# Banks shared in turns by two attention engines, and filler products ahead of the first exponentials

**Profiler page.** How to read it: one execution, slowest core, us unless ns; L and a number is a source line. 1 busy time by engine, 2 the same in 40 slices (tenths; PEclk the granted TensorE clock), 3 DMA queues, 4 the chain that set the end, 5 groups by cost and what they waited for, 6 DMA issues and landing times.

```text
span 497.4 us, 5579 instructions
## 1 busy us (share of the span) xinstructions
PE 403.3 (81%) x1936; PEld 216.7 (44%) x1936; DVE 306.8 (62%) x563; ACT 252.1 (51%) x495; POOL 79.7 (16%) x53
## 2 busy tenths in 40 slices
PE   3789998955787597757497887887999999999992
PEld 2576898424755287453121221232224444444341
DVE  5668886599658788454977777674024654373333
ACT  3755453697325567321157777766662334334330
POOL 6023450000024776200800000000000000000000
PEclk9999999975788899996759999998899999999997
DMA  7914000000000600065045000000011011101200
GB/s 248 248 42 160 10 1 0 1 0 1 1 0 1 170 0 2 1 171 83 1 128 128 2 1 3 2 2 1 2 64 43 1 50 36 43 22 42 64 0 21
DMA packets 24209, 22.31 MB, mean 45 GB/s; under 512 B 9151, under 2 KB 18885, under 8 KB 24181
## 3 DMA queue, kind: packets, MB, share of 16 engines
q1 hardware_dynamic: 23256, 20.94, 15.6%
q10 hardware_dynamic: 925, 1.02, 1.1%
HBM read 18.12 MB, written 3.70 MB: 44 GB/s over the span
## 4 chain that ended last, share of the span: by engine, by line
PE 56%; DVE 21%; ACT 9%; issue 5%; POOL 4%; DMA 3%; SPq 1%; ACTq 0%; DVEq 0%; POOLq 0%
PE ps L1083 12%; PE ps L1097 10%; PE ps L994 6%; PE ps L982 4%; DVE nm L1464 4%; PE ps L912 4%; ACT reg L727 3%; PE ps L875 3%; POOL reg L439 3%; PE ps L903 2%; PE ps L969 2%; PE ps L801 2%; DVE xn L1186 2%; PE ps L882 2%; PE ps L840 2%
## 5 line engine op out<-in xcount | busy, mean ns | idle before, releaser
L1464 DVE TENSOR_REDUCE nm<-ps 128x2 f32<-128x1024 f32 x64 | 75.0, 1218 | 19.8 <-PE ps L969 19.8
L727 ACT ACTIVATE reg<-ps 128x512 f32<-128x512 f32 x128 | 69.1, 592 | 29.1 <-PE ps L982 29.0
L1532 DVE TENSOR_TENSOR reg<-reg,ffnT 128x512 f32<-128x512 f32 x64 | 43.0, 691 | 55.8 <-ACT reg L709 41.2
L709 ACT ACTIVATE reg<-ps,cols 128x512 f32<-128x512 f32 x64 | 43.6, 688 | 54.6 <-PE ps L1083 54.6
L1083 PE MATMUL ps<-xT,wreg 128*128 128x512 f32 x128 | 62.7, 616 | 0.0
L1097 PE MATMUL ps<-reg,wreg 128*128 128x512 f32 x128 | 57.8, 594 | 0.0
L982 PE MATMUL ps<-prep,Kst 50*128 50x512 bf16 x128 | 37.3, 411 | 14.4 <-ACT reg L727 11.9
L420 POOL TENSOR_TENSOR reg<-reg,sr 128x1232 f32<-128x1232 f32 x16 | 35.9, 2248 | 39.1 <-DVE sr L1254 30.3
L912 PE MATMUL ps<-vreg,reg 128*128 128x128 f32 x320 | 38.1, 275 | 0.0
L912 PEld LDWEIGHTS ps<-vreg,reg 128*128 128x128 f32 x320 | 36.8, 192 | 0.2 <-issue 0.2
L1097 PEld LDWEIGHTS ps<-reg,wreg 128*128 128x128 f32 x128 | 23.9, 190 | 29.7 <-issue 28.5
(11 more groups left out here) (192 smaller groups left out, 564.4 us busy)
## 6 DMA issues: line engine op xcount, KB each, us to landing
ffnT<-probs_d SPq DMA_DIRECT2D x16, 256.0 KB, 3.2
wreg<-in_L_ffn_w SPq DMA_DIRECT2D x1, 2048.0 KB, 8.8
qk_stacks<-reg SPq DMA_DIRECT2D x8, 192.0 KB, 2.9
prep<-qk_stacks SPq DMA_DIRECT2D x8, 192.0 KB, 4.1
wreg<-in_L_xattn_w_q SPq DMA_DIRECT2D x2, 512.0 KB, 7.4
wreg<-in_L_xattn_w_k SPq DMA_DIRECT2D x2, 512.0 KB, 8.5
wreg<-in_L_xattn_w_v SPq DMA_DIRECT2D x2, 512.0 KB, 7.9
wreg<-in_L_xattn_w_o SPq DMA_DIRECT2D x2, 512.0 KB, 8.3
```

Of the source, the lines that this page charges most:

```text
L709: act.activation(hT[:, y % 2, c, :], ps[:, 2 + n % 2, :], ACT.Relu, bias=cols[:, y % E * EC + c:y % E * EC + c + 1]).then_inc(m_relu, 1)
L727: act.activation(Eb[:, n % NE, :], ps[:, 4 + n % 2, :], ACT.Exp, scale=SH ** -0.5).then_inc(a_exp, 1)
L1464: dve.tensor_reduce(nm[:, it % 2, 2 * p:2 * p + 2, t], ps[:, 2 * (a % 2):2 * (a % 2) + 2, :], AX.X, ALU.max, negate=True).then_inc(a_max, 1)
L1532: dve.tensor_tensor(hT[:, y % 2, c, :], hT[:, y % 2, c, :], pbc[:, y % PB], ALU.mult).then_inc(m_scaled, 1)
```

**Old kernel.**

- time, median of 3: 501.33 us (501.27 to 504.92)
- the profiled execution, its own time: 499.22 us
- its span: 497.4 us
- mean granted TensorE clock: 0.922
- TensorE (PE) busy: 403.3 us, 81%
- VectorE (DVE) busy: 306.8 us, 62%
- ScalarE (ACT) busy: 252.1 us, 51%
- GpSimd (POOL) busy: 79.7 us, 16%

**Computes.**

```python
q, k, v = split(x @ wqkv.T + bqkv)           # x: 2 x 512 x 128
scores = einsum('bhqd,bhkd->bhqk', q, k) / sqrt(8)
attn = softmax(scores, axis=-1)
ctx = einsum('bhqk,bhkd->bhqd', attn, v)
x = layernorm(x + ctx @ wo.T + bo)
probs = softmax(x @ gate_w + gate_b)
h = relu(einsum('bsd,edf->bsef', x, w1) + b1)
moe_out = einsum('bse,bsed->bsd', probs, einsum('bsef,efd->bsed', h, w2) + b2)
x = layernorm(x + moe_out)
```

**Change tried.** PSUM banks are given out in two rings. What TensorE hands to ScalarE (shifted scores, turned maxima, and the first batch's turned attention output and turned normed tokens) takes banks 4, 5 and 7 in turn: three instead of two for the shifted scores. What it hands to VectorE (max scores, and the turned outputs of the quads and the first output projection) takes the pairs of banks 0-1 and 2-3 in turn. A slot waits until the slot three (or two) places before it in its ring was read. TensorE's order in a step changes from max, shifted, shifted, max, shifted, shifted, values to shifted, max, shifted, shifted, values, max, shifted, with the turns between them. ScalarE copies turned maxima at the end of a step rather than inside the next. In the steps -5 to -1, ahead of the first exponentials, TensorE also forms after each pair of max scores one 128x256 float32 product of the identity into bank 4 or 5, which nothing reads.

```diff
+        SLOTS_E = []
+        for step in range(-3, GROUPS):
+            if step >= 0:
+                SLOTS_E += [("scores", 4 * step), ("scores", 4 * step + 1)]
+            SLOTS_E += [{20: ("turn", 0), 24: ("x1", 0)}[step]] if step in (20, 24) else []
+            if step >= 0:
+                SLOTS_E += [("scores", 4 * step + 2), ("scores", 4 * step + 3)]
+            if step % 4 == 1 and (step + 3) // 4 < B * QUADS:
+                SLOTS_E.append(("max", (step + 3) // 4))
+        SLOTS_M = []
+        for step in range(-LEAD, GROUPS - LEAD):
+            SLOTS_M.append(("scores", 2 * (step + LEAD)))
+            if step >= 6 and step % 4 == 2:
+                SLOTS_M.append(("pv", step // 4 - 1))
+            if step == 21:
+                SLOTS_M.append(("wo", 0))
+            SLOTS_M.append(("scores", 2 * (step + LEAD) + 1))
+        LAST_PV = max(n for kind, n in SLOTS_M if kind == "pv")
+
+        def e_i(kind, n):
+            return SLOTS_E.index((kind, n))
+
+        def e_bank(kind, n):
+            return (4, 5, 7)[e_i(kind, n) % 3]
+
+        def m_i(kind, n):
+            return SLOTS_M.index((kind, n))
+
+        def m_bank(kind, n):
+            return 2 * (m_i(kind, n) % 2)
...
+            def exponential(n):
+                act.wait_ge(a_s2, e_i("scores", n) + 1)
+                if n >= NE:
+                    act.wait_ge(a_pv, n // 4 - 1)
+                act.activation(Eb[:, n % NE, :], ps[:, e_bank("scores", n), :], ACT.Exp, scale=SH ** -0.5)\
+                   .then_inc(a_exp, 1)
...
-            for step in range(-1, GROUPS + 3):
+            for step in range(-3, GROUPS + 3):
                 if step >= 5 and step % 4 == 1:
                     pv_copy(step // 4 - 1)
-                if step - 1 in SIDE:
-                    gate(0, SIDE[step - 1])
-                if step == -1:
-                    max_rows(0)
+                if step in SIDE:
+                    gate(0, SIDE[step])
                 if 0 <= step < GROUPS:
-                    for j in range(4):
-                        if j == 0 and step % 4 == 2 and (step + 2) // 4 < B * QUADS:
-                            max_rows((step + 2) // 4)
-                        n = 4 * step + j
-                        act.wait_ge(a_s2, n + 1)
-                        if step >= 2:
-                            act.wait_ge(a_pv, step - 1)
-                        act.activation(Eb[:, n % NE, :], ps[:, 4 + n % 2, :], ACT.Exp, scale=SH ** -0.5).then_inc(a_exp, 1)
+                    exponential(4 * step)
+                    exponential(4 * step + 1)
+                    if step == 20:
+                        gate(0, "turn")
+                    elif step == 24:
+                        gate(0, "x1")
+                    exponential(4 * step + 2)
+                    exponential(4 * step + 3)
+                if step % 4 == 1 and (step + 3) // 4 < B * QUADS:
+                    max_rows((step + 3) // 4)
...
+            def to_act(kind, n):
+
+                if e_i(kind, n) >= 3:
+                    pe.wait_ge(a_exp, e_i(kind, n) - 2)
+                return e_bank(kind, n)
+
+            def to_dve(kind, n):
+                if m_i(kind, n) >= 2:
+                    pe.wait_ge(a_max, m_i(kind, n) - 1)
+                return m_bank(kind, n)
...
-                if n >= 2:
-                    pe.wait_ge(a_exp, n - 1)
+                bank = to_act("scores", 4 * g + j)
                 rows = slice(HALF * (j % 2), HALF * (j % 2) + SROWS)
-                pe.matmul(ps[:, 4 + n % 2, :], Kst[rows, b, 2 * quad + j // 2, t * P:(t + 1) * P],
+                pe.matmul(ps[:, bank, :], Kst[rows, b, 2 * quad + j // 2, t * P:(t + 1) * P],
...
             def max_turn(it):
                 pe.wait_ge(a_cut, 2 * (it + 1))
-                if it >= 3:
-                    pe.wait_ge(a_on, it - 2)
-
-                if it == QUADS + 2:
-                    pe.wait_ge(w_add, 1)
-                elif it == QUADS + 3:
-                    pe.wait_ge(g_step, 1)
-                bank = ps[0:2 * MPARTS, 7, :].bitcast(BF16).rearrange("p (g t) -> p g t", g=2)
+                bank = ps[0:2 * MPARTS, to_act("max", it), :].bitcast(BF16).rearrange("p (g t) -> p g t", g=2)
...
+            def keep_busy(step):
+
+                pe.matmul(ps[:, 4 if step < -3 else 5, 0:2 * P], ident[:], xT[:, 0:2 * P], start=True, stop=True)
+
             for step in range(-LEAD, GROUPS + 3):
 
                 if 0 <= step + LEAD - C_STEP < 3:
@@ -1118,23 +1189,42 @@
 
                     pe.wait_ge(v_ev, B)
                     pe.wait_ge(qk_ev, 2)
-                for j in range(4):
-                    if j == 2 and step in SIDE:
-                        gate(0, SIDE[step])
-                    if step + LEAD < GROUPS and j % 2 == 0:
-                        max_scores(step + LEAD, j // 2)
-                    if 0 <= step < GROUPS:
-                        shifted_scores(step, j)
-                    if step in AHEAD and j % 2:
-                        hidden(AHEAD[step][j // 2])
+                if 0 <= step < GROUPS:
+                    shifted_scores(step, 0)
+                if step + LEAD < GROUPS:
+                    max_scores(step + LEAD, 0)
+                if -5 <= step < 0:
+                    keep_busy(step)
+                if 0 <= step < GROUPS:
+                    shifted_scores(step, 1)
+                if step in (20, 24):
+                    gate(0, {20: "turn", 24: "x1"}[step])
+                elif step == 21:
+                    gate(0, "wo")
+                elif 6 <= step <= 22 and step % 4 == 2 or step in (27, 30, 34):
+                    pv_turn(step // 4 - 1)
+                if step in AHEAD:
+                    hidden(AHEAD[step][0])
+                if 0 <= step < GROUPS:
+                    shifted_scores(step, 2)
                 if 1 <= step <= GROUPS:
                     pv(step - 1)
+                if step + LEAD < GROUPS:
+                    max_scores(step + LEAD, 1)
+                if -5 <= step < 0:
+                    keep_busy(step)
+                if 0 <= step < GROUPS:
+                    shifted_scores(step, 3)
+                if step >= -3 and step % 4 == 1 and (step + 3) // 4 < B * QUADS:
+                    max_turn((step + 3) // 4)
+                if step == 25:
+                    gate(0, "logits")
+                elif step == 28:
+                    gate(0, "probs")
+                if step in AHEAD:
+                    hidden(AHEAD[step][1])
                 if GROUPS <= step:
                     expert_out(0, step - GROUPS)
-                if step >= 6 and step % 4 == 2:
-                    pv_turn(step // 4 - 1)
-                if step >= -3 and step % 4 == 1 and (step + 3) // 4 < B * QUADS:
-                    max_turn((step + 3) // 4)
...
-            SIDE = {(21, 0): "wo", (22, 1): "stats", (23, 0): "norm", (23, 1): "x1", (25, 0): "logits", (27, 0): "probs"}
+            SIDE = {(21, 1): "wo", (22, 1): "stats", (23, 0): "norm", (23, 1): "x1", (26, 0): "logits", (27, 0): "probs"}
...
-                if step_ >= 7 and step_ % 4 == 3:
+                if step_ in (27, 31, 35):
                     pv_norm(step_ // 4 - 1)
                 g = step_ + LEAD
                 for i in range(2):
+                    if i and 6 <= step_ <= 22 and step_ % 4 == 2:
+                        pv_norm(step_ // 4 - 1)
```

More of the change, by code:

```diff
@@ L214, in flamingo_gated_two_layers @@
         a_mrow = [sem(f"a_max_rows{n}") for n in range(2)]
-        a_s1, a_max, a_cut, a_mt, a_mc, a_s2, a_exp, a_pv, a_ot, a_ott, a_rec, a_on = (
-            sem("a_" + n) for n in ("scores", "max", "cut", "max_turned", "max_sb", "shifted", "exp", "pv", "pv_sb",
-                                    "pv_turned", "rec", "normed"))
+        a_s1, a_max, a_cut, a_s2, a_exp, a_pv, a_ot, a_ott, a_rec, a_on = (
+            sem("a_" + n) for n in ("to_dve", "taken_by_dve", "cut", "to_act", "taken_by_act", "pv", "pv_sb", "pv_turned",
+                                    "rec", "normed"))
         w_t, w_tc, w_mm, w_add, x1_step, x1_done = (
@@ L230, in flamingo_gated_two_layers @@
         LN_ORDER = [(n, b) for n in range(4) for b in range(B)] + [(4, 0), (4, 1), (5, 0), (5, 1)]
-        TR_ORDER = [(n, b) for n in range(5) for b in range(B)]
+        TR_ORDER = [(n, b) for n in range(4) for b in range(B)] + [(4, 1)]
         def ln_i(n, b):
@@ L351, in max_row @@
                 b, quad = divmod(it, QUADS)
-                sp.wait_ge(a_mc, it + 1)
+                sp.wait_ge(a_exp, e_i("max", it) + 1)
                 for h in range(2):
@@ L671, in max_rows @@
             def max_rows(it):
-                act.wait_ge(a_mt, it + 1)
+                act.wait_ge(a_s2, e_i("max", it) + 1)
                 if it >= 2:
                     act.wait_ge(a_mrow[it % 2], 32 * (it // 2))
-                act.activation(mrow[:, it % 2], ps[0:2 * MPARTS, 7, :].bitcast(BF16).rearrange("p (g t) -> p g t", g=2),
```

(142 more changed lines are left out.)

**Predicted.** No engine bounds the steady attention; hand-over waits on one loop of TensorE, ScalarE and VectorE do. Six quads at 2.0 us (12 us) plus 1 us at the first exponentials: 501.3 - 13 = 488.3 us, range 481 to 496.

**Effect.** New time over old: 0.9746, so faster.

The changed kernel takes 490.12 us in the median of four runs (485.82 to 501.85), the kernel before 501.3 us. The ratio is 0.9746, 95% interval 0.9696 to 0.9796: faster by 2.5%. The profiled execution took 489.28 us with a span of 487.4 us, against 497.4 us before.

What follows compares the result with a forecast made beforehand.

Steps and rivals of the forecast that it cites:

- The step of a quad: Steady attention: a quad of four steps falls from 13.66 to 11.7 us, not below about 11.0.
- How many quads: Attention: 2.0 us saved in each of some six quads, 12 us.
- The order: TensorE's list in the attention: new order spreads the max scores, sharing with the third bank the quad's fall to 11.7 us.
- shifted scores formed singly: Strongest counter-case, attention: run singly at 411 ns; with 1 us more a quad and filler delay, about 509 us; slower 0.04.
- The fillers: First exponentials: some 8 us of work up to step 2 shrink by 1 to 2 us; 1 counted.
- The condition in the prediction: First exponentials: the saving holds if the fillers raise the clock, at 0.50 with TensorE busy 4.83 of 5 us.
- The gate: Around the first gate: VectorE has more to do (16.44 of 20 us), so little is saved.
- The experts' part: Behind the attention: TensorE's own work, which only moves forward; no saving counted.
- under-count of nearly 2 at the first exponentials: Work up to step 2, some 8 us: shrinks by 1 to 2 us if fillers raise the clock; 1 counted.

**Why the prediction was right, and which steps of it missed.**

The forecast was 488.3 us with a range of 481 to 496; measured were 490.12 us, a gain of 11 us. The main cause is the third PSUM bank for ScalarE. With everything else of the change kept and the ring cut to two banks the gain was gone: 507.0 us in the median, ratio to before 1.0064 (1.001 to 1.0119). With the third bank and neither the new order nor the fillers the kernel took 489.7 us, ratio 0.9751 (0.9689 to 0.9813), where the whole change has 0.9746 (0.9696 to 0.9796). Every run with the third bank also had the later copy of the maxima and VectorE's ring; what these are worth by themselves was not measured. Four plain steps at 0.49 us would account for 1.96 us of the 2.23 us that a quad gained there (13.66 to 11.43).

*The step of a quad.* The forecast was that a quad of four steps shrinks from 13.66 to 11.7 us, because with two banks TensorE's last shifted scores, and the values' product behind them, wait for exponentials. Right: 11.70 us was measured. In a plain step the chain lost one of its two exponentials, 3.08 us to 2.59, and with two banks in the changed kernel it was 3.07 us again.

*How many quads.* The sum took some six quads at 2.0 us, 12 us. The profiles give 9.1: the six quads from the third to the twenty-seventh values' product went from 353.39 - 263.66 = 89.73 us to 342.32 - 261.66 = 80.66 us. The first four brought their 2.0 us each, 7.9 together; the last two, with the gate among them, only 1.2. This is the term that was mis-sized most. The changed kernel with its fillers taken out is 338.71 - 261.64 = 77.07 us there, which would be 12.7 saved: the difference is the fall of the clock at the gate, told below. (Part of the 12.7 is clock too, as the kernel before had a granted clock of only 0.91 and 0.84 in the two windows from 330 to 350 us.)

*The order.* The prediction let the new order of TensorE's list share the credit. In the steady stretch it has none: with the old order and three banks the first four of these quads took 45.7 us, 1.1 us less than the 46.8 of the changed kernel. The prediction feared that shifted scores formed singly, rather than side by side, would cost time. That was near a real cost, though a small one: one product took no longer, 393 ns on average against 401 with the old order and three banks, but the 128 of them kept TensorE busy for 38.5 us instead of 33.7, as fewer overlapped.

*The fillers.* The prediction gave them 1 us, if they raise the clock at the first exponentials. In the profiled run of the change they did (clock 1.00, and that stretch 2.9 us shorter than before together with the third bank), but this was one draw. The clock fell to half speed anyway, while or shortly after the fillers ran, in three of the five profiles of kernels with the early fillers. Where it fell while they ran, they held up the max scores, 1.69 us a pair instead of 1.13. Added alone to the kernel before they gave a ratio of 0.9984 (0.9953 to 1.0016); the changed kernel without them took 486.4 us. They are worth nothing that these runs can measure. The condition in the prediction was sound, its hold on the chip was not.

*The gate.* The prediction counted little there, as VectorE has more to do. 30.36 against 30.24 us seems to agree, but for another reason: where the clock stays up for most of this stretch it takes 26.6 to 27.1 us with three banks, so some 3.4 us were won and given back by a clock of 0.63 between 330 and 340 us in the profiled run. That is shown by the changed kernel without fillers, which stands at the same product at 322.67 us, keeps its clock at 1.00 and ends 3.7 us sooner.

The experts' part only moved forward, as forecast (147.2 and 146.4 us). The near agreement of 488.3 with 490.12 is luck in part: it hides an over-count of 3 us in the quads, an under-count of nearly 2 at the first exponentials, and 2.4 us lost ahead of the first row maxima, in work that the change does not touch.

**What to carry to other kernels.**

Where one engine's list feeds another through two buffers, read in the chain how many of the reader's items lie between two of the feeder's long items. A third buffer takes one off and needed no reordering here; look for it before reordering. Measure a stretch between two instructions of the same kind: a mark that the new order moves inside its step shifts time from one stage to the next. Before counting a saving per iteration, ask at which clock each stretch will run: the two quads around the gate gave 1.2 us with the fall of the clock and 4.8 us without it. And judge filler work by timed repeats and by taking it out: one profile with the clock up is a sample of something that varies.

**What the runs showed of the hardware that was not expected.**

TensorE's clock is not a function of the program alone: in three executions of the changed kernel (485.82 to 490.95 us) the mean granted clock was 0.921, 0.930 and 0.934. In the changed kernel and in the one without fillers TensorE idles for VectorE 2.12 and 2.10 us, and then 0.71 us, in the same place; behind it the granted clock fell to half speed (1.2 GHz) in one and stayed at 2.4 GHz in the other, for 3.6 us of difference in the stretch. Likewise five kernels had the early fillers and among them the same idle of 1.32 us ahead of the first exponentials. Right behind it the clock fell in two of them (in the one with the old order, max scores of 0.61 us from 244.68 us on) and held in three (in the changed kernel, 0.39 us at 245.44). The Trainium skill, in "TensorE: Matmul & The Clock Gate", Part 1, calls the number of matmuls that one and the same kernel runs at the lower clock at its start "run-variable". The traces agree with it in kind, in the middle of a kernel: two falls and three without one behind the same idle.

A 128x256 float32 filler grows when the clock falls: two records of 0.70 us in all became 1.22 us, and with the pair of max scores they filled 1.69 us, past VectorE's 1.13 us. A filler that fits the pause at full speed does not fit it at half speed, which is when it is wanted.
